# Idle products of 128 columns between the products of an RK4 stage and of the transition ahead of it

### Which function is being tuned?

```python
def _derivative(q, p, drive, coupling, bias):
    i_couple = jnp.tanh(q) @ coupling.T
    dq = q - q ** 3 / 3.0 - p + drive + i_couple + bias
    dp = EPSILON * (q + ALPHA - BETA * p)
    return (dq, dp)

def _rk4_step(q, p, drive, coupling, bias):
    dq1, dp1 = _derivative(q, p, drive, coupling, bias)
    dq2, dp2 = _derivative(q + 0.5 * DT * dq1, p + 0.5 * DT * dp1, drive, coupling, bias)
    dq3, dp3 = _derivative(q + 0.5 * DT * dq2, p + 0.5 * DT * dp2, drive, coupling, bias)
    dq4, dp4 = _derivative(q + DT * dq3, p + DT * dp3, drive, coupling, bias)
    q_next = q + DT / 6.0 * (dq1 + 2 * dq2 + 2 * dq3 + dq4)
    p_next = p + DT / 6.0 * (dp1 + 2 * dp2 + 2 * dp3 + dp4)
    return jnp.clip(q_next, -CLAMP, CLAMP), jnp.clip(p_next, -CLAMP, CLAMP)
# ahead of it, per token: out = (x - mean) / sqrt(var + eps) * gamma + beta
# x: (64, 32, 256); q, p: (64, 256); coupling: (256, 256); 32 steps in order
```

### What was edited?

Three places in TensorE's program get idle products (128x128 weights, 128 columns, bfloat16, all zero). Twenty-two go behind the mean's products of the transition, ahead of the wait for the squares, and write a bank of the coupling sums that the first product of sub-stage 1 starts anew. In the first sub-stage of the first step five go ahead of the wait for the low part and nine behind the low products. In each of the other 127 sub-stages seven go behind the low products, ahead of the next wait for a high part. Those of the integration write the bank that held the keys' mean squares, which nobody reads any more.

```diff
+BESIDE_L2, BESIDE_FIRST, BESIDE_RK = 22, (5, 9), 7
...
-            def keep_busy(n):
+            def keep_busy(n, bank=IDLE_BANK):
 
                 for _ in range(n):
-                    pe.matmul(ps[:, IDLE_BANK, 0:P], idle[:, :], idle[:, :], start=True, stop=True)
+                    pe.matmul(ps[:, bank, 0:P], idle[:, :], idle[:, :], start=True, stop=True)
...
             for c in range(KC):
                 r = pe.matmul(ps[:, MEAN_BANK, 0:ROWS * B], ones[:, :], xtb[:, T - ROWS:, c, :], start=c == 0, stop=c == KC - 1)
             r.then_inc(l_pe, 1)
+            keep_busy(BESIDE_L2, J_BANK[1])
             pe.wait_ge(l_act, 5)
...
                         for w_ in range(2):
                             for c in range(KC):
                                 product(couplings(k), c, kk, 0, w_, first=c + kk + w_ == 0)
+                    if t == 0 and k == 1:
+                        keep_busy(BESIDE_FIRST[0], RMS_BANK)
                     pe.wait_ge(rk_dve, at(t, RK_DVE, f"low{k}"))
                     for kk in range(KC):
                         for c in range(KC):
                             r = product(couplings(k), c, kk, 1, 0, last=kk == KC - 1)
                     r.then_inc(rk_pe, 1)
+                    keep_busy(BESIDE_RK if t or k > 1 else BESIDE_FIRST[1], RMS_BANK)
```

### What does the profiler show before the change?

One profiled execution on the slowest core, in us unless ns is written; L12 is line 12 of the kernel. 1 busy time (PEld: TensorE's weight loads), 2 busy tenths in 40 slices (PEclk: granted clock), 3 DMA queues, 4 the chain that ended last, 5 costly groups with the idle time before them and its releaser, 6 DMA issues.

```text
span 287.1 us, 11431 instructions; the slowest of 8 cores (285.9 to 287.1 us)
## 1 busy us (share of the span) xinstructions
PE 223.6 (78%) x4339; PEld 190.7 (66%) x4339; DVE 226.4 (79%) x1355; ACT 120.8 (42%) x561; POOL 143.4 (50%) x389
## 2 busy tenths in 40 slices
PE   8879999999999899899996656666666666665664
PEld 7656686878889798789885455555555555555553
DVE  4748758666876765555555899999999999999996
ACT  3558545344286454333343533333332333323231
POOL 3649939999351256455440254544443444333342
PEclk9999999999999955555555555555555555555555
DMA  6997999130000000000000000000000000000000
GB/s 130 283 308 248 275 303 355 55 113 0 0 3 2 3 2 2 3 5 2 5 3 2 0 3 2 3 11 3 3 5 2 13 2 3 2 10 3 3 2 13
DMA packets 5431, 15.73 MB, mean 55 GB/s; under 512 B 1024, under 2 KB 1664, under 8 KB 5248
## 3 DMA queue, kind: packets, MB, share of 16 engines
q1 hardware_dynamic: 4816, 14.42, 16.1%
q10 hardware_dynamic: 560, 0.58, 1.0%
HBM read 14.74 MB, written 0.26 MB: 52 GB/s over the span
## 4 chain that ended last, share of the span: by engine, by line
DVE 47%; PE 37%; DMA 6%; issue 5%; ACT 3%; SPq 1%; POOL 1%; DVEq 0%; POOLq 0%
PE ps L443 14%; PE ps L751 8%; DVE ps L1555 7%; DVE ps L1560 6%; DVE cubed L1569 5%; DMA raw<-qkv_w 5%; DVE th_h L1549 5%; DVE cubic L1565 4%; PE ps L542 3%; PE ps L761 2%; PE ps L713 2%; DVE s_p L1611 2%; DVE s_p L1599 2%; DVE Pp L1625 2%; DVE cubic L1583 1%
## 5 line engine op out<-in xcount | busy, mean ns | idle before, releaser
L891 PE MATMUL ps<-th_h,J_h 128*128 128x8 f16 x2048 | 77.8, 170 | 47.7 <-ACT th_h L1152 47.2
L891 PEld LDWEIGHTS ps<-th_h,J_h 128*128 128x128 f16 x2048 | 66.9, 106 | 58.8 <-ACT th_h L1152 57.9
L1152 ACT ACTIVATE th_h<-ps 128x16 f16<-128x16 f32 x127 | 23.3, 183 | 81.1 <-DVE ps L1555 81.1
L1569 DVE TENSOR_TENSOR_SCAN cubed<-cubic 128x64 f32<-128x64 f32 x128 | 36.5, 285 | 0.0
L1812 POOL TENSOR_TENSOR V__149<-Pp,Kt 128x64 f32<-128x64 f32 x32 | 10.2, 317 | 49.9 <-DVE Pp L1625 49.9
L751 PE MATMUL ps<-hp,hh_b 128*128 128x8 f16 x768 | 32.9, 170 | 2.1 <-DVE hp L1455 1.7
L751 PEld LDWEIGHTS ps<-hp,hh_b 128*128 128x128 f16 x768 | 27.6, 104 | 5.4 <-DVE hp L1455 2.9
L1555 DVE SCALAR_TENSOR_TENSOR ps<-ps,cubed 128x16 f32<-128x16 f32 x127 | 23.5, 185 | 1.3 <-PE ps L891 0.2
L1560 DVE SCALAR_TENSOR_TENSOR ps<-ps,cubed 128x16 f32<-128x16 f32 x127 | 23.5, 185 | 0.1
L1549 DVE TENSOR_TENSOR th_h<-ps,th_h 128x16 f16<-128x16 f32 x127 | 21.8, 172 | 0.0
L1154 ACT ACTIVATE ps<-ps 128x16 f32<-128x16 f32 x127 | 21.4, 168 | 0.1
(11 more groups left out here) (267 smaller groups left out, 645.6 us busy)
## 6 DMA issues: line engine op xcount, KB each, us to landing
raw<-qkv_w SPq DMA_DIRECT2D x6, 768.0 KB, 8.8
raw_wo<-out_w SPq DMA_DIRECT2D x4, 512.0 KB, 12.6
raw<-qkv_w SPq DMA_DIRECT2D x3, 512.0 KB, 8.0
f_raw<-ffn_w SPq DMA_DIRECT2D x2, 512.0 KB, 14.4
f_raw<-ffn_w SPq DMA_DIRECT2D x1, 1024.0 KB, 14.1
ada_sb<-ada_w SPq DMA_DIRECT2D x1, 768.0 KB, 11.4
hh<-w_hh SPq DMA_DIRECT2D x1, 768.0 KB, 12.6
ih_raw<-w_ih SPq DMA_DIRECT2D x1, 768.0 KB, 5.3
```

Source lines behind the costliest of these rows:

```text
L891: return pe.matmul(to[:, c * B:c * B + B], J_h[:, w_, kk, c * P:c * P + P], th_h[:, k % 2, part, kk * B:kk * B + B], start=first, stop=las ...
L1152: act.activation(th_h[:, k % 2, 0, :], before, ACT.Tanh).then_inc(rk_act, 1)
L1569: inc(dve.tensor_tensor_scan(flat(cubed[:, :, :]), factors(k), addends(k), 0.0, M, Ad))
```

### How long did it take before?

| | |
|---|---|
| time, median of 3 | 289.52 us (288.63 to 289.59) |
| span of the profiled execution, slowest core | 287.1 us (cores 285.9 to 287.1) |
| busy: TensorE, VectorE, ScalarE, GpSimd | 78%, 79%, 42%, 50% |
| chain that ended last, by engine | VectorE 47%, TensorE 37%, DMA 6%, issue 5%, ScalarE 3% |
| granted TensorE clock, 0 to 100 us | 1.00 |
| granted TensorE clock, 101 us to the end | 0.50 |
| TensorE near 8 to 10 us | 10 idle products and 16 short products; clock 1.00 |
| first and last update of the point (127 of them) | 160.5 and 283.6 us |

### Faster or slower?

New time over old: 1.0847, so slower.

The changed kernel takes 313.79 us (median of 4, 313.49 to 313.88), the kernel before 289.13 us (median of 4, 288.63 to 289.59): a ratio of 1.0847, 95% interval 1.0814 to 1.0879. It is 24.7 us slower; the prediction was 285.3 us.

A forecast was written before the change was run, and what follows sets the result against it. The prediction took VectorE's chain, 0.97 us a sub-stage, as the integration's floor. Savings of 3.8 us there and 0.4 us in the transition, 4.2 us in all, gave 285.3 us, range 283.6 to 288.3.

The forecast's parts named there:

- The bound: Integration sub-stage: VectorE's chain is the floor at 0.97 us, with 0.00 to 0.06 us, on average 0.03, being TensorE's.
- 0.57 us of free time: Each sub-stage: TensorE idles 0.40 us ahead of a group and issues its last product 0.17 us before the modelled end.
- Do the seven fit at the upper level?: Integration sub-stages: seven idle products, 0.055 us apart at the upper level, take 0.39 us and fit with little slack.
- Does the level hold?: Integration: products of 128 columns bring the upper clock level, and it holds there; chance of a faster kernel 0.78.
- a mix near 9 us: Near 9 us: short products, idle ones and waits at the upper level, taken as best sign that it holds in the integration.
- The size of the gain: Integration: 0.03 us saved in each of 127 sub-stages, 3.8 us, if the 16 products end 0.06 us sooner.
- The 0.4 us that the forecast added for the transition: Transition: 22 products fall in a wait of about 2.5 us; the two sums after it (1.1 and 1.0 us) shorten.
- The other side: Integration: clock stays at or falls back to 1.2 GHz, each sub-stage 0.20 us longer, 25 us in all, 315 us; chance 0.12.

### Why was the prediction wrong?

**The main cause.** In every execution six or seven of the eight cores ran the integration at 1.2 GHz with idle products that fit only at 2.4 GHz. There a sub-stage's 16 products and its seven idle ones occupy TensorE for 0.47 + 0.70 = 1.17 us, and the first of the next sub-stage's products stand behind them in program order; the round of the other engines is 0.97 us. On the slowest core the update of the point ran from 160.0 to 308.3 us, 126 rounds of 1.177 us; before, from 160.5 to 283.6 us, 0.977 us each. 126 x 0.200 = 25.2 us, against 24.7 us measured. With the sub-stages' idle products alone the kernel took 314.5 us, with four in place of seven 289.2 us, and with the seven kept but 26 more in the first two sub-stages' waits, which brought all cores to 2.4 GHz, 288.3 us.

**The bound.** The forecast took VectorE's chain as the floor of a sub-stage, with TensorE waiting 0.40 us ahead of a group; for the kernel before this was right. It then gave the idle products 0.57 us of free time. There is less: the round of 0.977 us less the 0.47 us that the 16 products occupy leaves about 0.50 us. Seven idle products at the lower level it put at 0.77 us, and the next group starts 0.70 us behind them. Both terms were 0.07 us too large, so their difference, the excess of 0.20 us a sub-stage, came out right by luck. Four idle products at about 0.10 us each fit into the 0.50 us and cost nothing.

**Do the seven fit at the upper level?** Yes. On the one core of the profiled execution that stayed at 2.4 GHz (span 283.8 us, the other seven 310 to 312 us) TensorE takes 23 products a round and the round is 0.96 us. The idle products were reckoned 0.055 us apart, and 24 of them in a row take 1.50 us at that level, (1.50 - 0.22) / 23 = 0.056 us. With 0.44 us for the 16 products and 0.39 us for the seven, 0.83 of 0.96 us is taken.

**Does the level hold?** This is the step that failed. The forecast took a mix near 9 us, where the clock was 1.00, as the sign that the level holds in the integration. Two of its rows:

```profile
8.72 0.56 PE L458 MATMUL ps<-cnd,ada_sb 128*128 128x8 f32 x4
9.13 0.33 PE L561 MATMUL ps<-idle 128*128 128x128 bf16 x3
```

The mix is less alike than it looks. Its short products are float32 and start 0.41 / 4 = 0.10 us apart, those of the integration are float16 and start 0.03 us apart. And there the level had only to be kept, as the clock is 1.00 from the span's start. In the integration it had to be raised from 0.50 in the transition and carried through the first sub-stages, and the way there was not looked at. Two of eight cores did not rise, and five of the six that rose fell again within 3 to 7 us. The mix of the steady sub-stages can hold the level: with 24 idle products behind each of the first six, all eight cores stayed at 1.00 to the end. With 26 more idle products in the first two sub-stages and nothing else changed, all eight rose and stayed up as well.

What made the five fall is shown only in part. On the slowest core the fall lies in a wait of 0.45 us, behind one of 0.62 us. But another core fell in the first sub-stage, with waits of 0.38 and 0.45 us in the transition and 0.17 us in the sub-stage behind it, and one fell near 162.3 us, after more than 2 us without a wait between its groups. The 26 products filled waits and added idle work at once, and no run has one without the other.

**Why a core that fell never came back.** With the level down the seven idle products take twice as long, the round stretches to 1.17 us, and TensorE is busy in every window, yet the clock stays at 0.50 for 150 us; with ten instead of seven it rose within some microseconds, on all cores. So the same program has two lasting states in this kernel, and a stretch of a few microseconds decides which of them a core is in. The Trainium skill, page "TensorE: Matmul & The Clock Gate", section "The HAM clock gate (the "warmup" mystery)", says that the default state is throttled and that activity releases it, and that the time of the release varies from run to run. The trace bears out the last two: six of eight cores rose behind the transition's 22 idle products, where the kernel before stayed at 0.50, and from execution to execution other cores were the fast ones, six of 32 in all. The default can't be seen in it, as the clock is 1.00 from the span's start. And the slowest core stood at 0.50 for 100 us in which the trace has TensorE 100% busy.

**The size of the gain.** The second step that failed, hidden by the first. The forecast counted 3.8 us in the integration, 0.03 us a sub-stage, as if a higher clock took TensorE off the path altogether. Between first and last update the fast core took 121.5 us (158.9 to 280.4) and before 123.1 us (159.6 to 282.7): 1.6 us. This is its timeline (start us, length us; L1561 and L1566 make the two forms of the next point, L894 is the group of 16, L563 the idle products):

```profile
241.01 0.19 DVE L1561 SCALAR_TENSOR_TENSOR ps<-ps,cubed 128x16 f32<-128x16 f32 x1
241.14 0.19 DVE L1566 SCALAR_TENSOR_TENSOR ps<-ps,cubed 128x16 f32<-128x16 f32 x1
...
241.47 0.58 PE L894 MATMUL ps<-th_h,J_h 128*128 128x8 f16 x16
...
241.91 0.55 PE L563 MATMUL ps<-idle 128*128 128x128 bf16 x7
241.98 0.18 DVE L1561 SCALAR_TENSOR_TENSOR ps<-ps,cubed 128x16 f32<-128x16 f32 x1
242.09 0.19 DVE L1566 SCALAR_TENSOR_TENSOR ps<-ps,cubed 128x16 f32<-128x16 f32 x1
```

The pair of VectorE's instructions lies 0.13 and 0.11 us apart, where 0.10 was hoped for. On average over 184 to 280 us it lies 0.118 us apart on this core and 0.132 us on the same core before. So the 0.03 us was read rightly, but only 0.014 us of it went: 127 x 0.014 = 1.8 us, beside 1.6 measured. What had to shorten is the group of 16, and it takes 0.58 us, against 0.59 at the lower level. Products of 8 columns start 0.44 / 16 = 0.028 us apart here, and 0.47 / 16 = 0.029 us at 1.2 GHz. The same page of the Trainium skill, section "Wait — 56ns, not 53.3ns?", has matmuls start no closer than about 25 ns however small they are; the trace agrees (0.026 to 0.028 us at the upper level). The spacing of the short products hardly follows the clock. Whether that interval sets it, or the load of weights that stands beside each product, no run here separates. Only the idle products got nearly twice as fast. Even with all eight cores at 2.4 GHz the kernel took 288.27 us beside 288.90 us, a ratio of 0.9991 (0.9965 to 1.0016). The 0.4 us that the forecast added for the transition can't be told from the spread of the cores. One of the sums behind it did shorten, from 1.01 to 0.59 us, but the first update moved by 0.1 us later on one core to 1.4 us earlier on another, and by 0.4 and 0.8 us earlier on the two whose level never rose.

**The other side.** The forecast named this outcome, the level stays at or falls back to 1.2 GHz, with 315 us; measured were 313.8 us. It gave it a chance of 0.12. The rows could have told it higher: the time is that of the slowest of eight cores, so each core has to get through, and in the kernel before every core had lost the level near 100 us with TensorE busy for most of the time.

### What carries over to other kernels?

Idle products that are to hold TensorE's clock must fit into the waits at the lower level too; sized for the upper one they turn any core that misses it into one that is bound by idle work, unless the mix lifts the level from there, as ten a round did here and seven did not. Follow the level from the place where it is raised to the steady loop, on every core, and take the slowest: here a few microseconds behind the rise decided, and 26 idle products placed there brought all eight cores up. And ask first what the real products gain: a group of 16 products of 8 columns went from 0.59 to 0.58 us.

### What did the runs show of the hardware?

- The level is not a function of the loop alone. Seven idle products of 128 columns among 16 of 8 columns held 2.4 GHz for some 120 us on all eight cores (round 0.96 us), and the same 23 products, back to back, never left 1.2 GHz (round 1.17 us). With ten idle ones among the 16 all eight cores left it (one run). With four, six cores rose and all were back at 1.2 GHz by 166 us.
- Products of 8 columns started 0.029 us apart at 1.2 GHz and 0.026 to 0.028 us at 2.4 GHz; those of 128 columns 0.107 us (ten take 1.02 us and seven 0.70) and 0.056 us.
- Idle products into banks that nobody reads at the time cost nothing while they fit into TensorE's waits: some 500 of them, nearly all at the lower level, moved the time by a ratio of 0.9991 (0.9974 to 1.0009).
